# The key turn of an attention kernel moved from TensorE to a DMA transpose

## The diff under test

The keys are turned by a DMA, and placed later into a third buffer.

SyncE issues one crossbar DMA transpose (`dma_start_transpose`) per batch in step 1, `tokst` to `kT` directly in SBUF, and the four placing DMAs in step 5 of the same period; before, they were issued ahead of step 1 of the next period. TensorE's key transposes and ScalarE's copy of `kT` go, and so do the waits that tied bank M1 to them. `kT` has two buffers and `kz` three. To make room, `raw_wsg` (raw weights of the shared expert) shares memory with `t1`, `t2` and `rot`, so its loads come later. The queries are turned as before.

```diff
-        kT = sb("kT", [P, QUADS, P], F16)
-        kz = [sb(f"kz{i}", [P, 4, QUADS, P], F16) for i in range(2)]
+        kT = [sb(f"kT{i}", [P, QUADS, P], F16) for i in range(2)]
+        kz = [sb(f"kz{i}", [P, 4, QUADS, P], F16) for i in range(3)]
...
             for w in (1, 0):
                 eng.wait_ge(consts2, 6)
+                if m.n >= 2 and w:
+                    eng.wait_ge(kT_in[m.par], 16 * m.half)
...
+            def turn_keys(m):
+
+                sp.wait_ge(tokst_ok, 2 * m.n + 1)
+                if m.n >= 2:
+                    sp.wait_ge(kz_in[(m.n - 2) % 3], 64 * ((m.n - 2) // 3 + 1))
+                sp.dma_start_transpose(kT[m.par][:, :, :], tokst[m.par][:, 1, :, :].rearrange("p h s -> p (h s)")).then_inc(kT_in[m.par], 16)
+
+            def place_keys(m):
+
+                if m.n < 3:
+                    sp.wait_ge(kz_zero, m.n + 1)
+                else:
+                    sp.wait_ge(st_mm, QUADS * (m.n - 2))
+                sp.wait_ge(kT_in[m.par], 16 * (m.half + 1))
+                for j in range(4):
+                    sp.dma_start(kz[m.third][32 * j:32 * j + 32, j, :, :],
+                                 kT[m.par][32 * j:32 * j + 32, :, :]).then_inc(kz_in[m.third], 16)
+
             def period(b):
-                m1, m4 = b + 1, b + 4
-                if inside(m1):
-
-
-                    if b.n < 1:
-                        sp.wait_ge(kz_zero, 2)
-                        sp.wait_ge(kT_ok, m1.n + 1)
-                    else:
-                        sp.wait_ge(exp_ok, QUADS * b.n)
-                    for j in range(4):
-                        sp.dma_start(kz[m1.par][32 * j:32 * j + 32, j, :, :],
-                                     kT[32 * j:32 * j + 32, :, :]).then_inc(kz_in[m1.par], 16)
+                m1, m2, m4 = b + 1, b + 2, b + 4
...
+                    if g == 1 and inside(m2):
+                        turn_keys(m2)
+                    if g == 5 and inside(m2):
+                        place_keys(m2)
...
-                    if g == 6 and inside(m2):
-                        at_least(act, kstT_mm, m2.n + 1)
-                        if inside(m1):
-                            act.wait_ge(kz_in[m1.par], 64 * (m1.half + 1))
-                        act.copy(kT[:, :, :], M1[:, :].bitcast(F16).rearrange("p (q t) -> p q t", q=QUADS)).then_inc(kT_ok, 1)
...
-                at_least(pe, kT_ok, m.n - 1)
...
-            def transpose_k(m):
-                at_least(pe, tokst_ok, 2 * m.n + 1)
-                at_least(pe, rope_ok, min(m.n + 2, NB))
-                for q in range(QUADS):
-                    ins = pe.transpose(M1[:, q * 64:q * 64 + 64].bitcast(F16), tokst[m.par][:, 1, 4 * q:4 * q + 4, :], identh[:, :])
-                ins.then_inc(kstT_mm, 1)
...
-                    if g == 5 and inside(m2):
-                        transpose_k(m2)
```

More of the change, by code:

```diff
@@ L62, in __init__ @@
     def __init__(self, n):
-        self.n, self.half, self.par = n, n // 2, n % 2
+        self.n, self.half, self.par, self.third, self.turn = n, n // 2, n % 2, n % 3, n // 3
     def __add__(self, k):
@@ L102, in __init__ @@
         self.first_in = sem("first_in")
-        self.pair_in = [sem(f"pair_in{n}") for n in range(RESIDENT)]
-        self.sem = sem
+        self.pair_in = {pair: sem(f"pair_in{pair}") for pair in range(RESIDENT, NPAIR)}
         self.w_gu = w_gu.rearrange("e (c p) f -> p e c f", p=P)
@@ L114, in more @@
         self.dn.append(memory[0:IH, gu:gu + dn].rearrange("p (e m n) -> p e m n", e=2, m=2))
-        self.pair_in.append(self.sem(f"pair_in{len(self.pair_in)}"))
     def load_first(self, eng, pair, part):
@@ L126, in load @@
         for e in range(2):
-            eng.dma_start(self.gu[place][:, e], self.w_gu[:, 2 * pair + e]).then_inc(self.pair_in[place], 16)
-        eng.dma_start(self.dn[place], self.w_dn[:, 2 * pair:2 * pair + 2]).then_inc(self.pair_in[place], 16)
+            eng.dma_start(self.gu[place][:, e], self.w_gu[:, 2 * pair + e]).then_inc(self.pair_in[pair], 16)
+        eng.dma_start(self.dn[place], self.w_dn[:, 2 * pair:2 * pair + 2]).then_inc(self.pair_in[pair], 16)
     def wait(self, eng, pair):
@@ L134, in wait @@
         else:
-            eng.wait_ge(self.pair_in[pair % len(self.gu)], 48)
+            eng.wait_ge(self.pair_in[pair], 48)
 class Ahead:
@@ L187, in attention @@
         xcT = [sb(f"xcT{i}", [P, 3, P]) for i in range(2)]
-        t1 = sb("t1", [P, 2 * D])
-        t2 = sb("t2", [P, 2 * D])
-        rot = sb("rot", [P, 2 * D])
+        turned = sb("turned", [P, 3, 2 * D])
+        t1, t2, rot = (turned[:, i, :] for i in range(3))
         tokst = [sb(f"tokst{i}", [P, 2, NH, SLOT], F16) for i in range(2)]
         qst = [sb(f"qst{i}", [P, QUADS, P], F16) for i in range(2)]
-        kT = sb("kT", [P, QUADS, P], F16)
-        kz = [sb(f"kz{i}", [P, 4, QUADS, P], F16) for i in range(2)]
+        kT = [sb(f"kT{i}", [P, QUADS, P], F16) for i in range(2)]
+        kz = [sb(f"kz{i}", [P, 4, QUADS, P], F16) for i in range(3)]
         V = [sb(f"V{i}", [P, NH * SLOT + SLOT]) for i in range(2)]
@@ L209, in attention @@
         turns = sb("turns", [P, 2, NB, 2, 2])
-        raw_wsg = sb("raw_wsg", [P, DK, 2 * SHARED])
+        raw_wsg = turned[:, :, :].rearrange("p a n -> p (a n)")[:, 0:DK * 2 * SHARED].rearrange("p (c n) -> p c n", c=DK)
         RC = sb("RC", [P, NB, 4, 2])
@@ L228, in attention @@
         rot_ok, hi_ok = ([sem(f"{n}_{w}") for w in "qk"] for n in ("rot_ok", "hi_ok"))
-        qstT_mm, kstT_mm, qst_ok, kT_ok = sem("qstT_mm"), sem("kstT_mm"), sem("qst_ok"), sem("kT_ok")
-        kz_in = [sem(f"kz_in{i}") for i in range(2)]
+        kT_in = [sem(f"kT_in{i}") for i in range(2)]
+        kz_in = [sem(f"kz_in{i}") for i in range(3)]
+        qstT_mm, qst_ok = sem("qstT_mm"), sem("qst_ok")
         v_mm, v_ok = sem("v_mm"), sem("v_ok")
@@ L343, in period @@
                     if b.n == -3:
-                        for i in range(2):
+                        for i in range(3):
                             pool.memset(kz[i][:, :, :, :].rearrange("p j q t -> p (j q t)").bitcast(F32), 0.0).then_inc(kz_zero, 1)
@@ L388, in period @@
                     if g == 1 and inside(m1):
-                            at_least(act, qstT_mm, m1.n + 1)
-                            at_least(act, st_mm, QUADS * b.n)
-                            act.copy(qst[m1.par][:, :, :], M0[:, :].bitcast(F16).rearrange("p (q t) -> p q t", q=QUADS)).then_inc(qst_ok, 1)
+                        act.wait_ge(qstT_mm, m1.n + 1)
+                        at_least(act, st_mm, QUADS * b.n)
+                        act.copy(qst[m1.par][:, :, :], M0[:, :].bitcast(F16).rearrange("p (q t) -> p q t", q=QUADS)).then_inc(qst_ok, 1)
                     if g == 2 and inside(o):
@@ L401, in period @@
                     if g in (3, 6) and 12 <= b.n < 12 + ahead.PARTS // 2:
-                        ahead.load(act, 2 * (b.n - 12) + g // 6, raw_wsg)
+                        if b.n == 13:
+                            act.wait_ge(tokst_ok, 2 * NB)
+                        ahead.load(act, (2 * (b.n - 12) + g // 6 + DK) % ahead.PARTS, raw_wsg)
                     if g == 7 and b.n == 14:
@@ L581, in logits_q @@
                 if u == 0:
-                    at_least(pe, qst_ok, m.n + 1)
-                    pe.wait_ge(kz_in[m.par], 64 * (m.half + 1))
+                    pe.wait_ge(qst_ok, m.n + 1)
+                    pe.wait_ge(kz_in[m.third], 64 * (m.turn + 1))
                 at_least(pe, max_ok, QUADS * m.n + u - 1)
@@ L586, in logits_q @@
                     at_least(pe, mxs_ok, 4 * m.n + u // 2)
-                pe.matmul(SB[u % 2][:, :], qst[m.par][:, u, :], kz[m.par][:, :, u, :], start=True, stop=True).then_inc(s_mm, 1)
+                pe.matmul(SB[u % 2][:, :], qst[m.par][:, u, :], kz[m.third][:, :, u, :], start=True, stop=True).then_inc(s_mm, 1)
             def transpose_max(m, half):
@@ L599, in logits_k @@
                 for j in range(4):
-                    ins = pe.matmul(STB[g % 2][:, j * P:j * P + P], kz[m.par][:, j, g, :], qst[m.par][:, g, :],
+                    ins = pe.matmul(STB[g % 2][:, j * P:j * P + P], kz[m.third][:, j, g, :], qst[m.par][:, g, :],
                                     start=True, stop=True)
```

## The program it belongs to

```python
x = x + xattn(layernorm(x), ctx, pos, pos, Wq, Wkv, Wout, bout)
x = x + moe(layernorm(x), ...)

def xattn(x, ctx, pos_map, ctx_pos_map, Wq, Wkv, Wout, bout):
    q = (x @ Wq).reshape(b, n, 32, 8)
    k, v = jnp.split(ctx @ Wkv, 2, axis=-1)          # each to (b, n, 32, 8)
    q = apply_axial_rope(q, pos_map)
    k = apply_axial_rope(k, ctx_pos_map)
    logits = jnp.einsum('bqhd,bkhd->bhqk', q, k) / np.sqrt(8)
    attn = jnp.einsum('bhqk,bkhd->bqhd', jax.nn.softmax(logits, axis=-1), v)
    return attn.reshape(b, n, 256) @ Wout + bout
```

## Where the time went without the edit

| what | before |
|---|---|
| profiled execution, its own time | 390.44 us |
| its span in the profile | 388.6 us |
| median of three runs | 395.02 us |
| TensorE matmul (PE) busy | 323.2 us, 83% |
| VectorE (DVE) busy | 240.6 us, 62% |
| ScalarE (ACT) busy | 200.7 us, 52% |
| GpSimd (POOL) busy | 145.9 us, 38% |
| copy of `kT` out of PSUM, ScalarE, 16 times | 16.1 us, 1008 ns each |
| copy of `qst` out of PSUM, ScalarE, each | 1012 ns |
| `kz<-kT` DMAs, 64 of 64 KB, issue to landing | 2.0 us |
| clearing one `kz` buffer on GpSimd (two took 3.55 us) | from 11.03 us on |

### One profiled run, no edit

The page is one execution under the profiler, slowest core; times in us unless marked ns, Lnnn a source line. Parts: engine busy times, 40 slices in busy tenths (PEclk is TensorE's granted clock), DMA queues, the critical chain, the costliest instruction groups (busy, mean ns, idle before and its releaser), DMA issues. The chain is left out here.

```text
span 388.6 us, 8814 instructions
## 1 busy us (share of the span) xinstructions
PE 323.2 (83%) x3094; PEld 216.2 (56%) x3094; DVE 240.6 (62%) x667; ACT 200.7 (52%) x390; POOL 145.9 (38%) x239
## 2 busy tenths in 40 slices
PE   0766998999999999999888377979999796999940
PEld 0444776777777777776566233455666662444420
DVE  4396677777777777777665445898933068444420
ACT  3236776776776777775667374543233531333310
POOL 4544443334444333444000210244488500444460
PEclk9999999999999999999999669989999999999995
DMA  7411104444444454532210033011043554942346
GB/s 175 158 35 36 35 18 129 116 122 134 115 135 131 113 140 113 147 104 84 64 31 2 0 135 140 3 28 54 2 131 93 179 167 122 294 99 30 42 50 222
DMA packets 33308, 38.13 MB, mean 98 GB/s; under 512 B 7808, under 2 KB 27568, under 8 KB 33200
## 3 DMA queue, kind: packets, MB, share of 16 engines
q1 hardware_dynamic: 22610, 22.03, 19.5%
q10 hardware_dynamic: 8030, 11.93, 10.9%
q0 software_dynamic: 2624, 3.61, 5.7%
HBM read 26.36 MB, written 8.96 MB: 91 GB/s over the span
## 5 line engine op out<-in xcount | busy, mean ns | idle before, releaser
L380 ACT ACTIVATE pw<-bank 128x512 f32<-128x512 f32 x128 | 76.9, 601 | 50.0 <-PE bank L611 38.7
L487 DVE TENSOR_REDUCE mx<-bank 128x4 f16<-128x512 f32 x128 | 87.5, 687 | 21.4 <-PE bank L587 21.1
L257 POOL TENSOR_TENSOR rot<-t 128x256 f32<-128x256 f32 x30 | 21.1, 726 | 92.5 <-DVE t L480 92.5
L587 PE MATMUL bank<-kz,qst 128*128 128x512 f16 x128 | 48.3, 378 | 5.9 <-issue 5.4
L600 PE MATMUL bank<-qst,kz 128*128 128x128 f16 x512 | 49.4, 219 | 2.1 <-DMA qst<-mxs 2.1
L600 PEld LDWEIGHTS bank<-qst,kz 128*128 128x128 f16 x512 | 37.8, 98 | 13.0 <-ACT pw L380 3.0
L921 POOL DMA_INDIRECT acc<-ac,dst x16 | 23.5, 1471 | 43.3 <-ACT ac L999 28.2
L611 PE MATMUL bank<-pw,V 128*32 128x128 f32 x1024 | 34.7, 276 | 0.0
L1247 PE MATMUL mbank<-hT,WSG 128*128 128x512 f16 (+1 forms) x144 | 32.0, 379 | 0.0
L611 PEld LDWEIGHTS bank<-pw,V 128*32 128x32 f32 x1024 | 25.9, 109 | 9.2 <-issue 7.5
L494 DVE COPY mxs<-bank 8x128 f16<-8x128 f16 x64 | 13.2, 206 | 20.8 <-PE bank L591 20.8
(11 more groups left out here) (195 smaller groups left out, 616.4 us busy)
## 6 DMA issues: line engine op xcount, KB each, us to landing
ring_gu<-in_L_ffn_w_gate_up ACTq DMA_DIRECT2D x20, 352.0 KB
kz<-kT SPq DMA_DIRECT2D x64, 64.0 KB, 2.0
ring_dn<-in_L_ffn_w_down ACTq DMA_DIRECT2D x10, 352.0 KB
ring_gu<-in_L_ffn_w_gate_up SPq DMA_DIRECT2D x8, 352.0 KB
X<-in_x SPq DMA_DIRECT2D x4, 512.0 KB, 7.3
table<-ac SPq DMA_DIRECT2D x8, 256.0 KB, 2.1
acc<-X SPq DMA_DIRECT2D x4, 512.0 KB, 2.9
out<-acc SPq DMA_DIRECT2D x4, 512.0 KB, 5.5
```

The costliest lines, as they stand in the source:

```text
L257: eng.tensor_tensor(rot[:, part], t1[:, part], t2[:, part], ALU.add).then_inc(rot_ok[w], 1)
L380: act.activation(pw[g % 4][:, :], STB[g % 2][:, :], ACT.Exp, scale=SCALE).then_inc(exp_ok, 1)
L487: dve.tensor_reduce(mx[u // 2 % 2][:, u % 2:8:2], SB[u % 2][:, :].rearrange("p (j t) -> p j t", j=4), axis=AX.X, op=ALU.max, negate=True). ...
L587: pe.matmul(SB[u % 2][:, :], qst[m.par][:, u, :], kz[m.par][:, :, u, :], start=True, stop=True).then_inc(s_mm, 1)
```

## Forecast, written ahead of the run

The prediction took TensorE to bound the attention (busy 151.24 of 162.5 us). From 395 us it took 14 us for key transposes and rotation waits and added 4 us of new idle time: 385 us, range 377 to 399.

## Measured

New time over old: 1.0295, so slower.

The changed kernel took 414.71 us (median of 12 runs, 400.82 to 419.73); the kernel before took 392.97 us beside it (median of 12, 388.9 to 396.13). The ratio is 1.0295, with a 95% interval of 1.0201 to 1.039: slower. That ratio rests on the two shortest executions of the change, 400.82 and 405.52 us; the other ten lie between 410.0 and 419.73, 5.5% above before by the medians, and the profiled one took 414.35 us (span 412.6).

A forecast was written before the change was run, and what follows sets the result against it.

The forecast's parts named there:

- the forecast gain of 10 us: Whole kernel: 395 us less 14 freed in the attention, plus 4 of new idle time, gives 385 us.
- TensorE sets the pace: Attention: TensorE busy 151.24 of 162.5 us; key transposes (9.8 us) and waits for VectorE's rotation (4.2 us) go, 14 us.
- The wait for the maxima may shrink: SyncE's queue: with placing DMAs behind the maxima, part of a 0.75 us TensorE wait may go; not in the sum.
- The 0.75 us wait in the timeline of before: Attention: TensorE stood 0.75 us waiting for a small maxima DMA; placing DMAs held SyncE's queue 3.22 us ahead of one.
- The way to 405 us: Attention: transpose holds the queue 5 us or more, TensorE waits 1.5 us in 16 periods; slower by over 2%: 0.17.
- 3 to 4 us of the freed time come back as idle time: Attention: other engines' latencies keep 3 to 4 us of TensorE's freed time as new idle time; 4 in the sum.
- up to 9.8 us of work: Attention, TensorE: the eight key transposes take 0.61 us per batch, 9.8 us over 16 batches.

## Afterwards

### Why the prediction was wrong

**The outcome and its main cause.** 385 us was forecast, from 377 to 399; the kernel took 414.71 us against 392.97 us before, 2.95% slower by the ratio and 5.5% by the medians. The main cause is the timing of two DMAs that the change does not touch. Each period the row maxima, 2 KB, go to the queries by a small DMA issued after step 5, and TensorE needs them at the start of the next period. ScalarE's load of 352 KB of down weights is issued as soon as step 6's logits are done. Before, the key transposes stood on TensorE between steps 5 and 6 and held that load back, so that it went out 0.65 to 0.87 us behind the maxima; without them it goes out 0.04 us ahead in seven of the ten periods that load expert weights, and the logits begin 4.5 to 5.3 us after the maxima's issue instead of about 2.2. TensorE's wait for the maxima grew from 2.1 to 23.5 us. Moving only that load one step later took the changed kernel to 392.6 us, where 9.7 us of the wait remained; moving it one step earlier in the kernel before, with the keys still on TensorE, took that one to 406.13 us and its wait to 16.5 us. Even at 392.6 us the changed kernel was only level with the kernel before (393.92 us beside it); against the kernel before with the load in the same later step (397.49 us) it was 4.9 us faster, and the forecast gain of 10 us was seen in no run.

**TensorE sets the pace, so what leaves its list shortens the period (14 us in all).** This held only in the periods without weight loads: the four of them in which keys are turned went from 11.49 to 10.75 us on average. That is 0.74 us each where the forecast had 0.87, so this term would be some 12 us for 16 batches (an estimate). In the loaded periods, the ones whose row was used for the sum, a DMA took over the pace, and the ten together became 23.8 us longer.

**The wait for the maxima may shrink, since the placing DMAs no longer stand ahead of them, and the transpose delays them only a little.** This is the step that failed: the wait was put at nothing in the sum and grew from 2.1 to 23.5 us. The forecast watched SyncE's queue alone, while the competitor is issued by ScalarE. The 0.75 us wait in the timeline of before was the sign that the maxima's DMA had no slack, and the down-weights load 0.87 us behind another of these DMAs was in the same timeline. The page "DMA: Bandwidth & Descriptors" of the Trainium skill, section "Issuing engines are not separate DMA queues", says that DMAs issued from different engines run on the same 16 DMA engines and interleave; the runs here agree, since the move of a load on ScalarE's side changed the wait for SyncE's DMA by about 14 us either way.

**The way to 405 us: the transpose sits on the queue ahead of the maxima of step 3.** The forecast's strongest way to the slower side had the right victim, the maxima, but the wrong cause: it wanted a transpose that holds the queue for 5 us or more. That its total of waiting, 24 us, is close to the 23.5 us measured is luck: it had 1.5 us in each of 16 periods, and the changed kernel had about 3 us in each of seven. The transpose took 1.27 us of SyncE's queue and landed in 3.9 us (3.1 to 6.2); the placing DMAs of step 5 waited for it twice, 2.8 us in all. With seven eighths of it left out the kernel took 422.53 us, with a plain copy in its place 417.22 us, and with the placing DMAs back at their old place 410.05 us: none of the change's own new DMAs is the main cause. In these four versions of the changed kernel the time rises with the number of loaded periods in which the load was issued close to the maxima (from 0.04 us ahead to 0.15 us behind): 6 of ten with the placing back, 7 in the change, 9 with the plain copy, 10 with one eighth. How much each new DMA adds by itself is not settled, since each also moves the others in time.

**3 to 4 us of the freed time come back as idle time.** This was too small, and the clock was missing from the sum. In the attention (31.6 to 220.3 us before, 31.7 to 240.4 after) TensorE's idle time rose from 16.9 to 32.7 us and its busy time from 171.78 to 176.02 us, though up to 9.8 us of work had left: 15.8 and 4.2 make the 20 us. The lower clock accounts for most of the added busy time: a mean granted clock of 0.91 over the 117 us from 57 to 174 us is 10.5 us of full-speed time (an estimate). The few us that are left are not explained. In one period of the changed kernel 3.2 us of waiting went with a granted clock of 0.51 over 7 us (134 to 141 us); four of its seven long waits were followed by such a fall. "TensorE: Matmul & The Clock Gate" of the Trainium skill, part 1, names 1.2 and 2.4 GHz as the two levels; the 0.51 and the 1.00 of this trace agree.

The part behind the attention took 172.2 us against 168.3 in the two profiles, at a mean granted clock of 0.91 against 0.93. That would account for some 3 us of it (an estimate: 2% of 170 us); why the clock differed there is open.

### What to carry to other kernels

Work on the busiest engine can also be what spaces two DMAs apart. Before taking it out, list every DMA issued in the same steps by any engine, find the small one that a wait hangs on, and see which large one will overtake it when the steps move together. If a large load is not urgent, try to tie it to a point safely behind every small one (not to the engine's own pace; no run here did this, and a step later it only met the next maxima). Count a wait of some 3 us on TensorE with the slower clock that may follow it.

### What the runs showed of the hardware that was not expected

- A few tenths of a microsecond decided it: in the changed kernel a 2 KB DMA issued 0.04 us after one of 352 KB on another engine's queue was used 4.5 to 5.3 us after its issue, and about 2.1 us after it when it was issued 0.7 us or more ahead. It need not be behind to be late: with the transpose replaced by a plain copy it was issued 0.15 us ahead and used after 4.7 us, and in another period 0.24 us ahead and used after 1.8 us. The spread of the changed kernel's times, 400.82 to 419.73 us against 388.9 to 396.13, would fit an order that is so nearly even, but this is not shown.
- A crossbar transpose of 128 x 1024 f16 within SBUF held SyncE's queue for 1.27 us and landed in 3.1 to 6.2 us, at the median 3.9 us.
- The kernel before with its load a step early waited for the maxima up to 2.0 us at a time and kept a clock of 0.99 from 57 to 180 us (it fell once, to 0.57 from 93 to 97 us, after the longest of these waits); the changed one, with waits of up to 3.3 us, fell to 0.91 from 57 to 174 us. The shorter waits cost no more than themselves: 14.4 us more waiting went with 12.2 us more time.
